# A vision block on one core: attention units of four images with 32 queries each and one unit of last queries, column halves for the last token tile, and earlier homes for two expert loads

### What is the reference?

```python
h = patches @ W                                   # (16, 36, 768) @ (768, 256)
n1 = layer_norm(h) * g1 + b1
q, k, v = split(n1 @ Wqkv + bqkv)                 # 16 heads of 16; rope on q and k
a = softmax(causal(q @ k.T / 4)) @ v              # 36 x 36 per image and head
x = h + (a @ Wo + bo)
t = layer_norm(x) * g2 + b2
x = x + gelu(t @ W1 + b1) @ W2 + b2               # 256 -> 1024 -> 256
h = layer_norm(h + x)
e = argmax(h @ Wr + br); gate = softmax(h @ Wr + br)[e]
y = gate * (gelu(h @ W1[e] + b1[e]) @ W2[e] + b2[e])   # one of 8 experts per token
out = layer_norm(h + y)
```

### What does the change do?

Attention goes by five units in the order 0, 1, 2, tail, 3. A main unit has four images with their first 32 queries, 32 rows each. The tail unit has the last four queries of all 16 images: its queries lie in a zero-filled tile, so that the scores of eight images add into the same 32 rows, and its probabilities are divided by their sums ahead of the transposes. In a main unit the probabilities are the stationary operand, and two columns of ones beside the values of each pair of heads give the row sums; the result has queries on rows, is divided there, and is turned by two transposes and copied. The values of the last two tiles are projected before the q and k of tile 3, and come back from DRAM in three parts. The products for the 64-row tile (token projection, second dense matrix) run as two accumulations, for odd and even steps, in rows 0 to 63 and 64 to 127 of a bank, which VectorE then adds. The first two spare `W1` loads go to `w2` and to `mid` with a part of `rows`; the others move two homes ahead, and their waits with them. The dense part's banks are turned by two. The diff, cut: where a function is replaced, the lines of before that go are mostly left out.

```diff
 PAIRS = IMGS // 2
-EARLY_IMGS = 2 * P // SEQ // 2 * 2
+QI = 4
+QT = 32
+TQ = SEQ - QT
+TAIL = -1
+UNITS = [0, 1, 2, TAIL, 3]
+NU = len(UNITS)
+MAINS = [u for u in range(NU) if UNITS[u] != TAIL]
+TI = IMGS * TQ
+QZ = 8 * QT
+V_PARTS = {1: (0, 6), 2: (6, 10), 4: (10, IMGS)}
 HG = 2
...
+        flat = "p k n -> p (k n)"
+        spare_homes = [[w2[:, :, :].rearrange(flat)],
+                       [mid[:, :, :].rearrange(flat), rows[:, 0:KT * F - NT * D]]]
+        spare_homes += [[we[:, e * EXP_W:e * EXP_W + KT * F]] for e in range(2 * GP - 2)]
+
+        def spare_w1_of(i, g, k):
+            at = (g * KT + k) * FG
+            for home in spare_homes[i]:
+                if at < home.shape[-1]:
+                    return home[:, at:at + FG]
+                at -= home.shape[-1]
+
         def place(r, s):
             return s // PER + GP // PER * r if r < RF else (r - RF) % 2 * GP + s
...
+                if i in V_PARTS:
+                    lo, hi = V_PARTS[i]
+                    for t in range(lo * SEQ // P, i + 1):
                         sp.wait_ge(vt_out[t], 16)
                     for j in range(HG):
                         sp.dma_start(vrep[SEQ * j:SEQ * (j + 1), lo:hi, :],
                                      v_dram.rearrange("(i k) c -> k i c", k=SEQ)[:, lo:hi, :])\
+                            .then_inc(vrep_in[i], 16)
             sp.wait_ge(bias_clear, 1)
...
+                i, lo = k % (2 * GP), 0
+                for dst in spare_homes[i]:
+                    n = dst.shape[-1]
+                    sp.dma_start(dst, we_d[ds(e, 1), :, lo:lo + n].rearrange("o p c -> (o p) c"))\
+                        .then_inc(spare_w1[i], 16)
+                    lo += n
 
             def spare_down(k, e):
...
@@ -419,29 +455,28 @@
             sp.wait_ge(meta_ready, 1)
             o = [owner(k) for k in (0, 1)]
             spare_up(0, o[0])
-            sp.wait_ge(up_slot[GP - 1], 1)
             spare_up(1, o[1])
             o += [owner(k) for k in (2, 3)]
-            sp.wait_ge(up_slot[PER - 1], 2)
+            sp.wait_ge(up_slot[PER - 1], 1)
             spare_up(2, o[2])
-            sp.wait_ge(up_slot[GP - 1], 2)
+            sp.wait_ge(up_slot[GP - 1], 1)
             spare_up(3, o[3])
             o += [owner(k) for k in (4, 5)]
+            sp.wait_ge(up_slot[PER - 1], 2)
+            spare_up(4, o[4])
+            sp.wait_ge(up_slot[GP - 1], 2)
+            spare_up(5, o[5])
+            o += [owner(k) for k in (6, 7)]
             sp.wait_ge(round_mm, 1)
             spare_down(0, o[0])
             spare_down(1, o[1])
             sp.wait_ge(up_slot[PER - 1], 3)
-            spare_up(4, o[4])
+            spare_up(6, o[6])
             sp.wait_ge(up_slot[GP - 1], 3)
-            spare_up(5, o[5])
-            o += [owner(k) for k in (6, 7)]
+            spare_up(7, o[7])
             sp.wait_ge(round_mm, 2)
             spare_down(2, o[2])
             spare_down(3, o[3])
-            sp.wait_ge(up_slot[PER - 1], 4)
-            spare_up(6, o[6])
-            sp.wait_ge(up_slot[GP - 1], 4)
-            spare_up(7, o[7])
             sp.wait_ge(round_mm, 3)
...
             def embed(i, k):
                 t0, n = TILES[i]
-                last = pe.matmul(bank[i][0:n, 0:D], xT[:, k, t0:t0 + n], tokw[:, k, :],
-                                 start=(k == 0), stop=(k == PATCH_K - 1))
+                at = 0 if i < NT - 1 else HALF * (k % 2)
+                step = 1 if i < NT - 1 else 2
+                last = pe.matmul(bank[i][at:at + n, 0:D], xT[:, k, t0:t0 + n], tokw[:, k, :],
+                                 start=(k < step), stop=(k >= PATCH_K - step))
                 if k == PATCH_K - 1:
                     last.then_inc(tok_mm, 1)
 
+            assert PATCH_K // 3 == 2
             for k in range(PATCH_K // 3):
                 pe.wait_ge(xt_in[k], 32)
-                for i in range(NT):
+                for i in range(NT - 1):
                     embed(i, k)
+            for k in range(PATCH_K // 3):
+                embed(NT - 1, k)
             for i in range(NT):
                 if i == NT - 1:
...
                     pe.wait_ge(res_ready, 2 * i + 2)
                 if i >= 2:
                     pe.wait_ge(qk_ready, i - 1)
-                    pe.wait_ge(vt_ready, i - 1)
+                if i == 2:
+                    pe.wait_ge(vt_ready, 1)
                 for k in range(KT):
...
             for i in range(NT):
+                if i == 3:
+                    pe.wait_ge(vt_ready, 2)
+                    pe.wait_ge(nT_ready[0], 4)
+                    project_v(3)
+                    pe.wait_ge(nT_ready[0], NT)
+                    project_v(4)
                 project_qk(i)
-                if i < NT - 1:
+                if i < 3:
                     project_v(i)
                 if i + 2 < NT:
                     transpose_tile(0, i + 2)
                 if i >= 2:
...
+            def scores(u):
+                pair = score[u % 2]
+                done = TOK if UNITS[u] == TAIL else (UNITS[u] + 1) * QI * SEQ
+                tiles = -(-done // P)
                 pe.wait_ge(qT_ready, tiles)
                 pe.wait_ge(km_ready, tiles)
+                if u == 0:
+                    pe.wait_ge(mask_ready, 3)
                     pe.wait_ge(qk_ready, NT)
...
+                    pe.wait_ge(vt_ready, NT)
+                if u >= 2:
+                    pe.wait_ge(dif_ready, u - 1)
+                if UNITS[u] == TAIL:
+                    pe.wait_ge(qz_ready, 2)
                     for half in range(2):
                         r = slice(64 * half, 64 * half + 64)
+                        for c in range(0, P, QT):
+                            pe.matmul(pair[c:c + QT, half * 512:half * 512 + 4 * SEQ], idtail[r, :], caus[r, 0:4 * SEQ],
+                                      start=True, stop=False, skip_group_check=True)
+                    for i8 in range(8):
+                        for t in range(KT):
+                            for half in range(2):
+                                r = slice(64 * half, 64 * half + 64)
+                                for grp in range(2):
+                                    im, c = 8 * grp + i8, 64 * t + QT * grp
+                                    last = pe.matmul(pair[c:c + QT, half * 512:half * 512 + 4 * SEQ],
+                                                     qz[r, t, im * QT:(im + 1) * QT], km[r, t, :, im * SEQ:(im + 1) * SEQ],
+                                                     start=False, stop=(i8 == 7), skip_group_check=True)
+                else:
+                    for half in range(2):
+                        r = slice(64 * half, 64 * half + 64)
+                        for c in range(QI):
+                            pe.matmul(pair[c * QT:(c + 1) * QT, half * 512:half * 512 + 8 * SEQ], id64[r, 0:QT], caus[r, :],
+                                      start=True, stop=False, skip_group_check=True)
+                    for t in range(KT):
+                        for half in range(2):
+                            r = slice(64 * half, 64 * half + 64)
+                            for c in range(QI):
+                                q0 = (QI * UNITS[u] + c) * SEQ
+                                at = half * 512 + t * 4 * SEQ
+                                last = pe.matmul(pair[c * QT:(c + 1) * QT, at:at + 4 * SEQ],
+                                                 qT[r, t, q0:q0 + QT], km[r, t, :, q0:q0 + SEQ],
+                                                 start=False, stop=True, skip_group_check=True)
                 last.then_inc(score_mm, 1)
...
+            def turn_probs(u):
+                if UNITS[u] == TAIL:
+                    pe.wait_ge(norm_ready, 1)
+                else:
+                    pe.wait_ge(prob_ready, u + 1)
+                if u >= 1:
+                    pe.wait_ge(pT_ready, u)
                 else:
                     pe.wait_ge(nT_ready[0], NT)
                     pe.wait_ge(qT_ready, NT)
                     pe.wait_ge(km_ready, NT)
+                for g in range(HP // 2 if UNITS[u] == TAIL else HP):
                     last = pe.transpose(bank45[0:HG * SEQ, g * P:(g + 1) * P],
...
+            def turn_out(u):
+                m = MAINS.index(u)
+                pe.wait_ge(on_ready, m + 1)
+                if u >= 1:
+                    pe.wait_ge(oT_ready, u)
+                else:
+                    pe.wait_ge(km_ready, NT)
+                for hf in range(KT):
+                    last = pe.transpose(bank[7][:, hf * P:(hf + 1) * P], on[:, m % 2, hf * P:(hf + 1) * P], ident)
+                last.then_inc(on_mm, 1)
+
+            def values(u):
+                b = bank[6]
+                pe.wait_ge(pT_ready, u + 1)
+                pe.wait_ge(vb_ready, PAIRS if UNITS[u] == TAIL else 2 * UNITS[u] + 2)
+                if u == 0:
+                    pe.wait_ge(ones_ready, 1)
+                elif u - 1 in MAINS:
```

(197 more changed lines are left out.)

144 lines of the change are left out of this document (40 added, 104 removed).

### What did one profiled run look like?

How to read it: one execution, slowest core, us unless ns; L and a number is a source line. 1 busy time by engine, 2 the same in 40 slices (tenths; PEclk the granted TensorE clock), 3 DMA queues, 4 the chain that set the end, 5 groups by cost and what they waited for, 6 DMA issues and landing times.

```text
span 183.2 us, 4816 instructions
## 1 busy us (share of the span) xinstructions
PE 157.8 (86%) x1958; PEld 106.4 (58%) x1958; DVE 114.5 (63%) x341; ACT 52.9 (29%) x124; POOL 55.1 (30%) x58
## 2 busy tenths in 40 slices
PE   0999999666988994999999999999999999993920
PEld 0578565244766763877888667855655555551400
DVE  0007899989599989991038866949463827456060
ACT  2002434347445405765200037033121304120000
POOL 1002049886299400399100000044402012020202
PEclk9999999999999999999999996999999999999696
DMA  5999702303400159999999911249999999996000
GB/s 163 312 389 424 294 29 81 103 8 82 92 4 5 30 193 429 426 436 422 433 422 436 420 54 45 89 91 347 353 382 414 419 420 422 417 427 271 21 7 16
DMA packets 9451, 45.03 MB, mean 246 GB/s; under 512 B 1382, under 2 KB 4457, under 8 KB 6098
## 3 DMA queue, kind: packets, MB, share of 16 engines
q1 hardware_dynamic: 8850, 43.29, 60.5%
q0 software_dynamic: 576, 1.38, 2.3%
HBM read 42.90 MB, written 1.97 MB: 245 GB/s over the span
## 4 chain that ended last, share of the span: by engine, by line
PE 61%; DVE 21%; DMA 8%; issue 5%; ACT 3%; POOL 1%; SPq 0%; POOLq 0%; DVEq 0%
PE bank L781 10%; PE bank L762 10%; PE bank L672 10%; PE bank L479 9%; PE bank L657 9%; DMA expert_w<-we_in 6%; DVE rinv L930 3%; DVE scr L886 3%; DVE expert_w L923 3%; DVE mx L922 3%; PE bank L687 2%; PE bank L729 2%; DVE scr L866 2%; DMA expert_w<-tokw_in 2%; PE bank L738 2%
## 5 line engine op out<-in xcount | busy, mean ns | idle before, releaser
L781 PE MATMUL bank<-expert_w,scr 128*32 128x256 f32 x384 | 24.3, 399 | 0.9 <-DMA expert_w<-we_in 0.9
L762 PE MATMUL bank<-expert_w,scr 128*32 128x256 f32 x368 | 21.0, 380 | 0.1
L479 PE MATMUL bank<-expert_w 128*128 128x256 f32 (+1 forms) x60 | 16.5, 432 | 4.2 <-DMA expert_w<-tokw_in 4.2
L781 PEld LDWEIGHTS bank<-expert_w,scr 128*32 128x32 f32 x384 | 12.3, 115 | 10.6 <-issue 1.8
L1306 POOL DMA_INDIRECT out<-res,eti x6 | 5.9, 991 | 41.5 <-DVE res L1100 34.8
L1290 POOL DMA_INDIRECT scr<-token_rows,tidi x6 | 6.3, 1046 | 38.8 <-DVE tidi L1026 37.9
L1211 ACT ACTIVATE scr<-bank 128x256 f32<-128x256 f32 x24 | 9.2, 385 | 29.6 <-PE bank L762 29.6
L672 PE MATMUL bank<-w,scr 128*128 128x256 f32 (+1 forms) x80 | 17.6, 380 | 0.0
L657 PE MATMUL bank<-nT,expert_w 128*128 128x256 f32 (+1 forms) x64 | 16.4, 409 | 1.3 <-ACT nT L1135 1.3
L1089 DVE SCALAR_TENSOR_TENSOR res<-bank,scr 128x256 f32<-128x256 f32 x6 | 2.9, 484 | 23.0 <-PE bank L781 23.0
L479 PEld LDWEIGHTS bank<-expert_w 128*128 128x128 f32 (+1 forms) x60 | 11.6, 203 | 8.4 <-DMA expert_w<-tokw_in 4.2
(11 more groups left out here) (155 smaller groups left out, 282.2 us busy)
## 6 DMA issues: line engine op xcount, KB each, us to landing
expert_w<-we_in SPq DMA_DIRECT2D x8, 2048.0 KB, 19.7
expert_w<-we_in SPq DMA_DIRECT2D x15, 1024.0 KB, 10.7
expert_w<-xT_in SPq DMA_DIRECT2D x6, 288.0 KB, 4.0
expert_w<-w_in SPq DMA_DIRECT2D x1, 1024.0 KB, 10.8
w<-w_in SPq DMA_DIRECT2D x1, 1024.0 KB, 11.9
w<-we_in SPq DMA_DIRECT2D x1, 1024.0 KB, 6.7
const<-consts_in SPq DMA_DIRECT2D x1, 832.0 KB, 6.4
expert_w<-tokw_in SPq DMA_DIRECT2D x6, 128.0 KB, 5.1
```

Source lines behind the costliest of these rows:

```text
L479: last = pe.matmul(bank[i][0:n, 0:D], xT[:, k, t0:t0 + n], tokw[:, k, :], start=(k == 0), stop=(k == PATCH_K - 1))
L762: last = pe.matmul(bank[s][g * SL:(g + 1) * SL, 0:FG], xeT[:, r % 2, k, s * SL:(s + 1) * SL], w2[:, g * KT + k, :] if (r, s) == (RF, 0) el ...
L781: last = pe.matmul(y[s * SL:(s + 1) * SL, 0:D], ehT[:, r % 2, s, j * SL:(j + 1) * SL], w2_of(place(r, s), j), start=False, stop=(j == FT - 1))
```

### How fast was the old version?

| measure | value |
|---|---|
| time, median of 3 runs (range) | 185.2 us (185.11 to 186.38) |
| profiled execution, its own time | 185.52 us |
| span of the profiled execution | 183.2 us |
| TensorE busy / VectorE busy, whole span | 157.8 us / 114.5 us |
| 21.00 to 40.00 us (q, k, v and rotation): TensorE / VectorE / GpSimd busy | 16.06 / 18.40 / 13.63 of 19.00 us |
| 40.00 to 65.30 us (attention): TensorE / VectorE / ScalarE busy | 21.49 / 22.33 / 12.93 of 25.30 us |
| 119.40 to 165.40 us (expert rounds): TensorE busy, DMA share | 45.96 of 46.00 us, 0.95 |
| attention, transposes of the probabilities, 64 in all | 8.5 us |
| attention, maximum / difference, 8 each | 747 / 757 ns for one |

### What happened to the run time?

Change in run time: +4.1%.

The changed kernel takes 193.11 us (median; 191.23 to 194.34) against 185.16 us for the kernel before: 1.0414 times as long, 95% interval 1.036 to 1.0467. Some executions of every kernel here take one to five per cent longer at a lower granted clock; the times given are medians over all executions, and the ratios with their intervals are formed without those longer ones. The profiled execution took 193.31 us, its span is 190.9 us against 183.2.

| from ... to | before, us | after, us | difference |
|---|---|---|---|
| start ... first matmul of q and k | 21.08 | 19.27 | -1.81 |
| ... first matmul of the scores | 19.21 | 20.44 | +1.23 |
| ... first matmul of the dense part | 31.87 | 38.86 | +6.99 |
| ... first matmul of the expert rounds | 47.26 | 46.35 | -0.91 |
| ... end of the last expert matmul | 55.64 | 57.82 | +2.18 |

A forecast was written before the change was run, and what follows sets the result against it. The prediction took TensorE's own work to make up most of the chain that ends last. Gains of 2.5 + 0.9 + 0.5 + 2.7 less 0.4 made 6.2 us, so 179.0 us, between 175.5 and 182.5.

The forecast's parts named there:

- attention: Attention stage: 25.3 us before, taken to become 22.8 us, a gain of 2.5 us.
- the expert rounds: Last expert round: 2.7 of 3.4 us of waits for weights saved by loads that start earlier.
- the new value matmuls: Attention values: 512 narrow instructions at 18 ns, 9.4 us, against 9.2 us for values and sums before.
- VectorE would be relieved and TensorE would set the pace: Attention: VectorE falls from 22.3 to about 12 us busy; TensorE, 21.5 us before, sets the pace and saves little.
- The transposes of the probabilities: Attention on TensorE: transposes fall from 64 to 36, from 8.5 to about 4.8 us.
- Token projection: 64-row tile: twelve matmuls in halves save about 1.4 us; an added VectorE sum of about 0.45 leaves 0.9.
- rotations: Before attention: earlier value tiles put one VectorE sum ahead of the last rotations, 0.4 us lost.
- Dense part: 64-row tile in halves: of VectorE's 0.92 us wait, less an added sum of 0.42, 0.5 us is gained.
- loads that start earlier leave a shorter queue at the end: Expert rounds, spare weights: earlier loads were to remove 2.7 of the last round's 3.4 us of waits.
- The unnamed wait in the last round: Last expert round: 2.52 us, counted with 0.91 us as waiting for weights, 3.4 us together.
- The way to the other side: Tail unit: 384 thin instructions cost 40 to 50 ns, not 18, adding some 10 us; about 189 us; slower 0.06.

### Why was the prediction wrong?

The forecast was 179.0 us, a gain of 6.2 us; the kernel became 8 us slower. Two terms of the sum failed, attention (forecast to gain 2.5 us, it lost 7.0) and the expert rounds (forecast to gain 2.7, they lost 2.18).

**The main cause is the values in attention, above all the tail unit's 128 value matmuls of 4 columns.** The prediction gave the new value matmuls 9.4 us, "against 9.2 us for values and sums" before, and so no loss. The 9.4 was near (4.0 us in the main units and 5.9 in the tail, 9.9 us). The step that failed is the 9.2: it adds two groups, 4.7 and 4.5 us, that run at the same time. One of the eight pairs of images before, values on L600 and row sums on L605:

```profile
46.96 0.34 PE L600 MATMUL bank<-scr,expert_w 72*32 72x36 f32 x16
47.12 0.31 PE L605 MATMUL bank<-scr,const 72*32 72x72 f32 x8
47.24 0.32 PE L600 MATMUL bank<-scr,expert_w 72*32 72x36 f32 x16
47.37 0.31 PE L605 MATMUL bank<-scr,const 72*32 72x72 f32 x8
```

That is 0.72 us for a pair (46.96 to 47.68), so about 5.8 us in all, and the new form costs some 4 us more. Of its 9.9 us the tail's values take 5.9 in one piece, 2.9 of them with TensorE idle and waiting for nothing that the profile names. With the same columns in 8 matmuls of 64 (which leaves out that each image's queries meet that image's own values) they take 0.43 us, and the stretch from the first scores to the dense part falls from 38.86 to 33.43 us: 5.4 of the 7.0 us lost there.

**Why they take so long: TensorE was short of instructions.** Its gaps come every 126 to 128 matmuls, each with a weight load; instructions come in 16 KB, in attention no faster than every 3.5 us, and each gap ends 2.3 to 2.7 us after such a transfer begins; and with longer matmuls put among the thin ones (those of few columns) the gap of 1.20 us in the tail's scores went, so that 1.3 us of added work made them 0.08 us longer.

The other terms:

- **The rest of attention.** The prediction saw rightly that VectorE would be relieved and TensorE would set the pace. But beside the values it gave nothing for gaps in the tail's scores (1.2 us), for the eight turns of the outputs (1.7 us), or for the clock. Counting overlapping time once, the scores went from 6.3 to 8.4 us with their gap, and the output projection, in part at the lower level after the change, from 5.1 to 6.7 us. The transposes of the probabilities fell from 8.5 to 6.2 us, not to the forecast 4.8. In all TensorE was busy for 28.7 us in place of 25.6, and idle for 10.1 in place of 6.3; the idle time without a named cause alone is 4.3 us.
- **The clock.** In three stretches between 38 and 72.3 us TensorE was at the lower of its two levels, where before it had none there. Around the first fall it waited 1.05 and 2.46 us for VectorE, ahead of the scores, and before the second 1.76 us for ScalarE; with seven filler matmuls (whose results nobody reads) in the waits for VectorE alone, the clock stayed up to 49 us in both kernels that had them. With the tail's values merged, the kernel with these fillers took 0.984 and the one without 1.003 times the time of before (both alter the results and so the routing, so the two are to be compared with each other). How that gain comes about is not shown, for in the traces the dense part begins at the same time in both. The third stretch begins between 59.4 and 62.1 us in every kernel with the new attention, gaps in the values or not; its cause is open. With fillers ahead of the scores and among the tail's thin matmuls it lasted 17 us, and the time was 197.5 us.
- **Token projection (forecast to gain 0.9 us) and rotations (forecast to lose 0.4).** Together these came true: the scores began 0.58 us earlier (39.71 against 40.29), where the forecast was 0.5. The stage of q, k, v and rotations took 1.23 us longer, but that is no loss of its own: with the 64-row products in halves alone, and no value tile moved, the scores began 0.54 us earlier although the first matmul of q and k came 1.18 us earlier. The loss of 0.4 us for moving the value tiles is not shown.
- **Dense part, forecast to gain 0.5 us.** It was 0.91 us shorter. VectorE's wait of 0.92 us went and a sum of 0.43 came: from the last norm of the tile before to that of the 64-row tile it took 3.36 us (111.72 to 115.08) in place of 3.92 (105.30 to 109.22), so the mechanism was right. With the halves alone the same half microsecond showed there (3.37 us), but the clock was low for 6.8 us behind it in place of 3.4, and the whole stage was 0.40 us longer than before.
- **Expert rounds, forecast to gain 2.7 us, lost 2.18.** The step that failed is "loads that start earlier leave a shorter queue at the end". The first load was issued 2.25 us behind the start of the rounds, 1.91 before, and the stream from there on kept the DMA engines busy for 0.94 of 49.6 us, before 0.95 of 48.5. With the new order of the spare loads alone it was 0.95 of 48.5 us, the last weights let TensorE go on 51.0 us behind the start of the rounds against 50.4 before, and the time stood still (0.9997, interval 0.9957 to 1.0036). In the profiled execution of the full change that was 51.8 us, 1.45 us later than before, and the last 58 matmuls, more of them at the lower clock (0.60 on average against 0.68), took 5.99 in place of 5.26 us; the two make up the 2.18.
- **The unnamed wait in the last round.** Of the two waits that the prediction added up there, 2.52 and 0.91 us, the larger named no releaser and is no wait for weights by the code, in which the matmul behind it comes ahead of them. With the tail merged one of 2.76 us came without any wait for weights behind it. The unnamed wait ends, before and in six of the other kernels, 2.7 to 2.9 us after a transfer of instructions begins, which suggests the same shortage of instructions and does not prove it. It cost nothing by itself before, since the wait for weights behind it ended last.

The way to the other side that the prediction named, thin instructions in one piece in the tail, is the one that came true in kind: 23 ns per value instruction in place of 18 (5.9 us over 256) and 28 ns over the scores with their masks (3.85 us over 136). But that is some 2.7 us above 18 ns, not the 10 us that it named. That its 189 us lies nearer to the measured 193.1 than the forecast is in part luck, for the values before, the clock and the expert rounds made up the rest. It was given 6 chances in 100.

### What carries over to other kernels?

Count instructions, not only columns: here a long run of matmuls of a few columns was bound by how fast the instructions came, and the profile shows that as idle time with no releaser that recurs after equal numbers of instructions. A longer matmul among them cost little where it fitted into such a gap, and much where the clock was low (1.15 us each); fewer, wider matmuls were the cure. Before adding up the busy times of two groups, see on the timeline whether they run at the same time (9.2 us of values and sums took 5.8). Where a queue of loads keeps the DMA engines busy for 0.95 of the time, asking earlier for its later parts does not end it earlier. Read an unnamed wait as unexplained rather than giving it to the named wait beside it, and ask what hole a moved piece of work leaves on TensorE, since a wait of a few microseconds can be paid for a second time in the clock.

### What did the runs show of the hardware?

- Thin matmuls can follow each other at 9.7 ns (128 of 4 columns, as the profile counts them, in 1.24 us) as long as the instructions are there. Then come gaps of 0.69 to 2.21 us, each of which ends 2.3 to 2.7 us after a transfer of 16 KB of instructions begins.
- In the kernel with all the fillers TensorE stayed at its lower level for 17.0 us, from 59.4 to 76.4, in which its records are busy for 15.64; that stretch holds the thin value matmuls.
- Bringing forward the requests of spare weights did not bring their end forward: the last ones came 51.0 us behind the start of the rounds with the new order, 50.4 with the old.
